# Residuals of three layer norms summed by identity matmuls in PSUM, and a scale folded into a weight

### Which function is being tuned?

```python
x = _layernorm(x + _L0_attn_ref(x, ...))   # linear attention, 16 heads of 8
x = _layernorm(x + _L0_ffn_ref(x, ...))    # blockwise FP4 quantize, gate/up/down, inner width 352
x = _layernorm(x + _L1_attn_ref(x, ...))   # softmax attention, window of 64, rotary
x = _layernorm(x + _L1_ffn_ref(x, ...))    # ternary weights, width 512, last: einsum(h, w3_w) * w3_s

def _layernorm(x, axis=-1, eps=1e-05):
    m = jnp.mean(x, axis=axis, keepdims=True)
    v = jnp.var(x, axis=axis, keepdims=True)
    return (x - m) / jnp.sqrt(v + eps)
```

### What does the change do?

The residual adds of the first three norms leave VectorE: the residual rows are multiplied by the identity on TensorE and accumulated onto the matmul's result in PSUM. The statistics and the rows are then read from PSUM, and the buffers `ln_a` and `ln_w` go. In the fourth norm the scale is multiplied into the turned weight `w3_T` once, before the loop, so that the multiply L758 goes and the add reads PSUM; the semaphore that the multiply raised is now raised by the small memset behind the statistics.

```diff
--- before.py
+++ after.py
@@ -132,8 +132,7 @@
         x2 = sb("x2", [P, NT, P])
         x3 = sb("x3", [P, NT, P])
         x_out = sb("x_out", [P, NT, P])
-        ln_a, ln_w = (sb(n, [P, NT, P]) for n in ("ln_a", "ln_w"))
-        ln_r = [ln_a, ln_a, ln_w, x_out]
+        ln_r = {3: x_out}
         ln_st = [sb(f"ln_st{k}", [P, NT, 6]) for k in range(4)]
         ln_mv = [sb(f"ln_mv{k}", [P, NT, 2]) for k in range(4)]
         ln_ve = sb("ln_ve", [P, 4, NT])
@@ -246,7 +245,7 @@
             ([f4_q[:, k * P:(k + 1) * P] for k in range(6, 9)], down_T[:, :, :]),
         ]
         EARLY_TURNS = 2
-        HH_TURNED = 5 + 2 * NK
+        HH_TURNED = W3_TURN = 5 + 2 * NK
         F4_TURN = len(turns) - 3
 
         SPLIT_TURN = 3
@@ -592,7 +591,11 @@
                     dst = turns[g][1]
                     if g % 2 == 1:
                         dve.wait_ge(w_turned, g + 1)
-                        dve.tensor_copy(dst, turned(g)).then_inc(w_dve, 1)
+                        if g == W3_TURN:
+                            dve.wait_ge(d_ffn, 16 * LOADS["ffn"])
+                            dve.tensor_tensor(dst, turned(g), s3_row[:, :].unsqueeze(1).to_broadcast([P, NK, P]), ALU.mult).then_inc(w_dve, 1)
+                        else:
+                            dve.tensor_copy(dst, turned(g)).then_inc(w_dve, 1)
                     if SPLIT_TURN <= g < SPLIT_TURN + len(lows):
                         dve.wait_ge(w_act if g % 2 == 0 else w_dve, g // 2 + 1)
                         low = lows[g - SPLIT_TURN].rearrange("p (k n) -> p k n", n=P)
@@ -607,24 +610,33 @@
             def norm_sums(i, k, z, resid, part=0):
 
                 at, tiles = 4 * (NORM_PARTS[k] * i + part), norm_tiles(k, part)
-                dve.tensor_tensor(ln_r[k][:, tiles, :], z, resid[:, tiles, :], ALU.add).then_inc(l_step[k], 1)
-                dve.wait_ge(l_step[k], at + 1)
-                for t in range(tiles.start, tiles.stop):
-                    last = dve.bn_stats(ln_st[k][:, t, :], ln_r[k][:, t, :])
-                last.then_inc(l_step[k], 1)
+                if resid is not None:
+                    dve.tensor_tensor(ln_r[k][:, tiles, :], z, resid[:, tiles, :], ALU.add).then_inc(l_step[k], 1)
+                    dve.wait_ge(l_step[k], at + 1)
+                    for t in range(tiles.start, tiles.stop):
+                        last = dve.bn_stats(ln_st[k][:, t, :], ln_r[k][:, t, :])
+                    last.then_inc(l_step[k], 1)
+                else:
+                    for t in range(tiles.start, tiles.stop):
+                        last = dve.bn_stats(ln_st[k][:, t, :], z[:, t - tiles.start, :])
+                        if t == tiles.start:
+                            last.then_inc(l_step[k], 1)
+                    last.then_inc(l_step[k], 1)
                 dve.wait_ge(l_step[k], at + 2)
-                dve.memset(ln_go[:, :], 0.0)
+                clear = dve.memset(ln_go[:, :], 0.0)
+                if k == 3:
+                    clear.then_inc(v["z3"], 1)
                 for t in range(tiles.start, tiles.stop):
                     last = dve.bn_aggr(ln_mv[k][:, t, :], ln_st[k][:, t, :])
                 last.then_inc(l_step[k], 1)
 
-            def norm_rows(i, k, dst, part=0):
+            def norm_rows(i, k, dst, z, part=0):
 
                 n, tiles = NORM_PARTS[k] * i + part, norm_tiles(k, part)
                 dve.wait_ge(l_step[k], 4 * n + 3)
                 dve.wait_ge(l_rstd[k], n + 1)
                 for t in range(tiles.start, tiles.stop):
-                    last = dve.tensor_scalar(dst[:, t, :], ln_r[k][:, t, :], ln_mv[k][:, t, 0:1], ln_rs[k][:, t:t + 1],
+                    last = dve.tensor_scalar(dst[:, t, :], z[:, t - tiles.start, :], ln_mv[k][:, t, 0:1], ln_rs[k][:, t:t + 1],
                                              ALU.subtract, ALU.mult)
                 last.then_inc(l_step[k], 1)
 
@@ -652,10 +664,10 @@
 
             def a_norm(j):
                 dve.wait_ge(p["za"], j + 1)
-                norm_sums(j, 0, by_tile(bank[1]), x_in)
+                norm_sums(j, 0, by_tile(bank[1]), None)
 
             def a_normed(j):
-                norm_rows(j, 0, x1)
+                norm_rows(j, 0, x1, by_tile(bank[1]))
 
             def a_quant(j):
                 dve.wait_ge(l_step[0], 4 * j + 4)
@@ -675,10 +687,10 @@
 
             def a_norm2(j):
                 dve.wait_ge(p["z2"], j + 1)
-                norm_sums(j, 1, by_tile(bank[DOWN_BANK]), x1)
+                norm_sums(j, 1, by_tile(bank[DOWN_BANK]), None)
 
             def a_normed2(j):
-                norm_rows(j, 1, x2)
+                norm_rows(j, 1, x2, by_tile(bank[DOWN_BANK]))
 
             def b_proj(i):
                 for n in range(2):
@@ -726,10 +738,10 @@
 
             def b_norm(i, half):
                 dve.wait_ge(p["zw"], 2 * i + half + 1)
-                norm_sums(i, 2, by_tile(bank[SUM_BANK[half]])[:, 0:NT // 2, :], x2, half)
+                norm_sums(i, 2, by_tile(bank[SUM_BANK[half]])[:, 0:NT // 2, :], None, half)
 
             def b_normed(i, half):
-                norm_rows(i, 2, x3, half)
+                norm_rows(i, 2, x3, by_tile(bank[SUM_BANK[half]])[:, 0:NT // 2, :], half)
 
             def c_turn(i):
                 dve.wait_ge(a["xTf"], i + 1)
@@ -755,18 +767,13 @@
             def c_out(i):
                 dve.wait_ge(p["zf"], i + 1)
                 dve.wait_ge(d_out, 16 * (i + 1))
-                dve.tensor_tensor(x_out[:, :, :], by_tile(bank[OUT_BANK]), s3_row[:, :].unsqueeze(1).to_broadcast([P, NT, P]),
-                                  ALU.mult).then_inc(v["z3"], 1)
-
-            def c_norm(i):
-                dve.wait_ge(v["z3"], i + 2)
-                norm_sums(i, 3, x_out[:, :, :], x3)
+                norm_sums(i, 3, by_tile(bank[OUT_BANK]), x3)
 
             STEPS = {"a_state": a_state, "a_scores": a_scores, "a_norm": a_norm, "a_normed": a_normed,
                      "a_quant": a_quant, "a_up": a_up, "a_quanth": a_quanth, "a_norm2": a_norm2, "a_normed2": a_normed2,
                      "b_proj": b_proj, "b_turnqk": b_turnqk, "b_max": b_max, "b_split": b_split, "b_out": b_out,
                      "b_norm": b_norm, "b_normed": b_normed, "c_turn": c_turn, "c_gate": c_gate, "c_hidden": c_hidden,
-                     "c_out": c_out, "c_norm": c_norm}
+                     "c_out": c_out}
             dve.wait_ge(zeroed, 2)
             dve.wait_ge(zeroed_v, 2)
             dve.wait_ge(d_x, 16)
@@ -883,8 +890,9 @@
             def a_norm(j):
                 pe.wait_ge(a["ya"], j + 1)
                 for t in range(NT):
-                    last = pe.matmul(bank[1][:, t * P:(t + 1) * P], yT_a[:, t * P:(t + 1) * P], out0_T[:, :],
-                                     start=True, stop=True)
+                    pe.matmul(bank[1][:, t * P:(t + 1) * P], yT_a[:, t * P:(t + 1) * P], out0_T[:, :],
+                              start=True, stop=False)
+                    last = pe.matmul(bank[1][:, t * P:(t + 1) * P], ident, x_in[:, t, :], start=False, stop=True)
                 last.then_inc(p["za"], 1)
 
             def a_turnq(j):
@@ -913,8 +921,9 @@
                 for t in range(NT):
                     pe.wait_ge(a["hqT"], NT * j + t + 1)
                     for k in range(3):
-                        last = pe.matmul(bank[DOWN_BANK][:, t * P:(t + 1) * P], hid4_T[:, t, k, :], down_T[:, k, :],
-                                         start=(k == 0), stop=(k == 2))
+                        pe.matmul(bank[DOWN_BANK][:, t * P:(t + 1) * P], hid4_T[:, t, k, :], down_T[:, k, :],
+                                  start=(k == 0), stop=False)
+                    last = pe.matmul(bank[DOWN_BANK][:, t * P:(t + 1) * P], ident, x1[:, t, :], start=False, stop=True)
                 last.then_inc(p["z2"], 1)
 
             def b_turn(i):
@@ -1044,8 +1053,9 @@
                 pe.wait_ge(v["yw"], 2 * i + half + 1)
                 for k in range(NT // 2):
                     t = half * NT // 2 + k
-                    last = pe.matmul(bank[SUM_BANK[half]][:, k * P:(k + 1) * P], yT_w[:, t * P:(t + 1) * P], a1_T[:, 3, :],
-                                     start=True, stop=True)
+                    pe.matmul(bank[SUM_BANK[half]][:, k * P:(k + 1) * P], yT_w[:, t * P:(t + 1) * P], a1_T[:, 3, :],
+                              start=True, stop=False)
+                    last = pe.matmul(bank[SUM_BANK[half]][:, k * P:(k + 1) * P], ident, x2[:, t, :], start=False, stop=True)
                 last.then_inc(p["zw"], 1)
 
             def c_turn(i):
```

### What does the profiler show before the change?

One profiled execution on the slowest core, in us unless ns is written; L12 is line 12 of the kernel. 1 busy time (PEld: TensorE's weight loads), 2 busy tenths in 40 slices (PEclk: granted clock), 3 DMA queues, 4 the chain that ended last, 5 costly groups with the idle time before them and its releaser, 6 DMA issues.

```text
span 924.6 us, 28466 instructions
## 1 busy us (share of the span) xinstructions
PE 711.9 (77%) x12787; PEld 558.5 (60%) x12787; DVE 539.8 (58%) x1057; ACT 331.4 (36%) x489; POOL 111.5 (12%) x139
## 2 busy tenths in 40 slices
PE   2555578998689978988689878987789877975685
PEld 1453456676467756676467656676567755762574
DVE  4255565766469455856477556846576647854331
ACT  1312143434235333534244424623344514520251
POOL 2000000121002100111002100210002101220021
PEclk9857697999899978999799979998799979995788
DMA  6000000000000000000000000000000000000000
GB/s 208 1 13 1 1 3 15 1 1 15 15 2 1 14 4 15 1 1 15 14 2 1 14 4 15 1 2 14 15 2 1 14 4 3 1 5 10 2 1 11
DMA packets 13496, 10.65 MB, mean 12 GB/s; under 512 B 753, under 2 KB 12097, under 8 KB 13377
## 3 DMA queue, kind: packets, MB, share of 16 engines
q1 hardware_dynamic: 13376, 8.74, 3.2%
HBM read 6.64 MB, written 2.10 MB: 9 GB/s over the span
## 4 chain that ended last, share of the span: by engine, by line
issue 41%; DVE 27%; PE 24%; POOL 4%; ACT 3%; SPq 1%; POOLq 0%; DMA 0%; DVEq 0%; ACTq 0%
PE quad L1089 3%; DVE shared L573 3%; PE quad L916 2%; DVE hid_q L576 2%; POOL ln_rs L387 2%; DVE hh_nat L574 2%; PE quad L1082 2%; PE quad L1078 2%; PE quad L1079 2%; DVE rope_c L723 2%; DVE q_amax L565 2%; DVE hh_nat L568 2%; DVE ln_st L613 1%; DVE hid_f L749 1%; DVE q_sc L566 1%
## 5 line engine op out<-in xcount | busy, mean ns | idle before, releaser
L710 DVE TENSOR_REDUCE max_w<-quad 128x16 f32<-128x1536 f32 x32 | 56.2, 1756 | 56.2 <-PE quad L970 56.0
L385 POOL TENSOR_TENSOR ln_ve<-ln_mv,eps 128x4 f32<-128x4 f32 (+1 forms) x40 | 7.9, 197 | 643.2 <-DVE ln_mv L618 643.2
L392 POOL TENSOR_TENSOR hid_f<-shared,hid_f 128x512 fp32r<-128x512 f32 x32 | 44.6, 1394 | 132.9 <-ACT hid_f L507 132.7
L1082 PE MATMUL bank<-hid_f,hh_T 128*128 128x512 f32 x128 | 50.9, 398 | 0.4 <-POOL hid_f L392 0.4
L1078 PE MATMUL quad<-hid_f,hh_T 128*128 128x512 f32 x128 | 51.1, 400 | 0.0
L1078 PE MATMUL bank<-hid_f,hh_T 128*128 128x512 f32 x128 | 50.7, 396 | 0.0
L1079 PE MATMUL bank<-hid_f,hh_T 128*128 128x512 f32 x128 | 50.0, 391 | 0.0
L1082 PE MATMUL quad<-hid_f,hh_T 128*128 128x512 f32 x128 | 49.9, 390 | 0.0
L1079 PE MATMUL quad<-hid_f,hh_T 128*128 128x512 f32 x128 | 49.8, 389 | 0.0
L993 PE MATMUL quad<-qT_w,shared_w 32*128 32x96 f32 (+2 forms) x1024 | 36.9, 289 | 16.1 <-ACT hh_nat L498 14.9
L458 ACT ACTIVATE shared<-bank 32x512 f32<-32x512 f32 x32 | 18.8, 588 | 84.8 <-PE bank L819 84.2
(11 more groups left out here) (220 smaller groups left out, 1789.6 us busy)
## 6 DMA issues: line engine op xcount, KB each, us to landing
x_in<-in_L_attn_X_dram SPq DMA_DIRECT2D x8, 256.0 KB, 2.8
hh_nat<-in_L_ffn_h_w_dram SPq DMA_DIRECT2D x2, 1024.0 KB
out_dram<-x_out SPq DMA_DIRECT2D x8, 256.0 KB, 2.4
shared_w<-in_L_ffn_w_w_dram SPq DMA_DIRECT2D x2, 256.0 KB
cst<-in_consts_dram SPq DMA_DIRECT2D x1, 436.0 KB, 3.6
x<-in_L_ffn_w_w_dram SPq DMA_DIRECT2D x1, 256.0 KB
yT_w<-in_L_attn_w_attn_dram SPq DMA_DIRECT2D x1, 192.0 KB, 2.6
shared_w<-in_L_ffn_w_down_dram SPq DMA_DIRECT2D x1, 176.0 KB, 2.5
```

The costliest lines, as they stand in the source:

```text
L392: nc.gpsimd.tensor_tensor(hid_f[1][:, 1, o, :], h_f[:, o, :], hid_f[1][:, 0, o, :], ALU.subtract).then_inc(g_lo, 1)
L710: dve.tensor_reduce(max_w[:, t, :, :], by_head(quad).rearrange("p r m k n -> p r m (k n)"), AX.X, ALU.max, negate=True).then_inc(v["max"], 1)
L1082: last = pe.matmul(ps, w[:, 0, k, :], x[:, 1, k, :], start=False, stop=(k == NK - 1))
```

### How long did it take before?

| what | value |
|---|---|
| median of 3 runs (lowest to highest) | 929.98 us (927.47 to 939.68) |
| the profiled execution's own time, and its span | 926.77 us, 924.6 us |
| TensorE matmul (PE), busy | 711.9 us, 77% of the span, 12787 instructions |
| TensorE weight load (PEld), busy | 558.5 us, 60% |
| VectorE (DVE), busy | 539.8 us, 58%, 1057 instructions |
| ScalarE (ACT), busy | 331.4 us, 36% |
| GpSimd (POOL), busy | 111.5 us, 12% |
| chain that ended last, by engine | issue 41%, DVE 27%, PE 24%, POOL 4%, ACT 3% |
| granted TensorE clock, mean | 0.881 |

### Did it help?

Run time went up by 0.67%.

The changed kernel takes 933.88 us (median; 928.99 to 943.78), the kernel before 927.91 us (922.59 to 939.68), each measured twenty times. The ratio is 1.0067, 95% interval 1.004 to 1.0094: slower by 4 to 9 us. The profiled execution's span is 929.3 us beside 924.6 us.

What follows compares the result with a forecast made beforehand. It took a chain passing between engines, mostly held by TensorE where the change acts, as the bound. 2.3 us in each of seven passes, 16 us, plus about 1 us, less 0.7 us, gave some 16 us more: 945 us, range 932 to 957.

Steps and rivals of the forecast that it cites:

- the first norm's added matmuls: First norm, between L886 and the scores L993: eight more TensorE instructions cost 0.9 to 1.7 us, taken as 1.2 us.
- the second's: Second norm, behind L916: eight more TensorE instructions in a run of matmuls cost 0.9 us a pass.
- the third's: Third norm: four instructions a half cost 0.45 to 0.7 us, a 0.42 us add goes; about 0.1 us a half.
- the 2.68 us of the prediction: Second norm, L916: time read for 24 TensorE instructions, 0.11 us each, the better of two paces used for pricing.
- The lost adds: VectorE's adds, 0.69 us twice and 0.42 us twice a pass: the first norm's does not pay for its added matmuls.
- The way to 915 us: Whole loop: added matmuls fall into TensorE's waits, lost adds, 2.2 us a pass, all come off the chain; 915 us.
- so nothing is given back: Start of next pass, behind the second norm: TensorE has 1.92 us of issue, no wait for VectorE; no gain.
- The first half pass: Half pass counted beside the seven passes: about 1 us more.
- The last pass's 0.7 us: Loop's end: L758 goes, but TensorE does not wait for it, so only the last pass gains 0.7 us.

### Why the prediction had the direction and missed the size

The prediction was 945 us, some 16 us slower; measured were 933.88 us, 6 us slower (ratio 1.0067, interval 1.004 to 1.0094). The main cause of the slowdown is the added residual matmuls on TensorE: with them alone left out the changed kernel took 923.2 us, 10.7 us less, and that is below the kernel before (927.5 us beside it, ratio 0.9959, 0.9928 to 0.9989).

Point by point:

- The prices were near. The prediction put 1.2 us on the first norm's added matmuls, 0.9 us on the second's and 0.2 us net on the third's, 2.3 us a pass. The stages grew by 0.91, 0.89 and 0.24 us, 2.04 us a pass, as means of two profiled executions of each kernel. At full clock one norm's eight instructions cost 0.9 us: the first norm changed alone took 1.98 us for sixteen where eight take 1.08 us. That the first norm's 1.2 us is near is luck: it was taken between two paces of TensorE, 0.11 and 0.22 us an instruction, which were its two clock levels. At full clock the changed kernel took 2.36 to 2.38 us there in five of fourteen passes, some 1.3 us over 1.08 us, since a stop without a releaser fell between the new matmuls. (The 24 instructions at the second norm took 2.84 us by the trace, not the 2.68 us of the prediction; the price hardly moves by it.)
- The lost adds paid little, as said. At the second norm TensorE is busy until the last layer, and its stage is 16.3 us with the add and without it; behind the first norm the stage up to the softmax's first reciprocal is 10.16 us at full clock either way. Only at the third norm VectorE's add is on the chain, worth 0.65 us a pass against 0.90 us of matmuls. The way to 915 us, in which all lost adds come off the chain, was not there.
- The step that failed is "so nothing is given back" at the start of the next pass. It looked only for a wait for VectorE and took the pace of TensorE's own instructions there as fixed. Before, the granted clock fell to 0.50 (the 1.2 GHz level) within the start of six of seven passes, behind 1.4 to 2.0 us without an instruction (4.8 us ahead of the first pass), and the stage took 12.2 to 12.5 us; after, it stayed at 1.00 (2.4 GHz) in six of seven, and the stage took 10.8 us with the same instructions. A second profile of each kernel showed the same counts. That gave back 1.14 us a pass. The stage behind it was another 0.60 us shorter, but not by the clock alone as far as is shown: its mean clock rose from 0.78 to 0.84, and its stops without a releaser shrank from 2.78 to 2.07 us a pass.
- By the prices alone, 2.04 us in seven passes less 0.7 us at the end, the change would have cost 13.6 us. In the profiled executions what was given back left some 0.3 us a pass. The measured 6 us over the whole execution is nearer to 0.9 us a pass; single executions of the kernel before lay up to 26 us apart (914.83 to 940.4), so profiles carry the lengths of stages and the medians carry the total.
- The first half pass, put at 1 us more, showed nothing that can be told from noise: the first pass began at 109.84 and 112.80 us before, at 109.19 and 112.31 us after. The last pass's 0.7 us was there: from the last layer's first matmul to the end 12.82 us became 12.10 us.

The clock's gain is not only that of two profiles: the mean granted clock was 0.893 to 0.914 in the twenty executions of the changed kernel (mean 0.91) and 0.862 to 0.905 in forty of the kernel before (mean 0.88). Why it stays up is not settled. At the start of the passes no one part is needed for it: the first or the second norm changed alone kept it up in five of seven starts, the kernel with the matmuls left out in four, and the scale's fold alone in none (12.4 to 12.5 us). But in those kernels it fell more in other stages, and their mean over ten to twelve executions was the old 0.88; only the whole change had more. The idle time ahead of the start does not tell the cases apart: the clock fell behind 1.43 us in a pass before and stayed up behind 1.95 us in a pass after. Whether added work as such keeps it up is not shown: with every residual matmul issued twice the mean clock was 0.88 again and the time 998 us, 64 us more. 22 us of these came at the start of the passes, where TensorE stopped for another 1.8 to 2.0 us inside the first transposes of six passes, and in five of them the clock fell behind it. No run held the clock still, so its share is read from stages and was not isolated.

The rows that VectorE now reads from PSUM take 404 to 406 ns each where 342 to 344 ns were taken from SBUF. The Trainium skill's "VectorE: DVE Perf Modes", section "Why PSUM operands drop a tier", says that any PSUM operand caps the perf mode, for fp32 at 1x; these rows are slower from PSUM, by some 60 ns for a 128x128 tile, which agrees.

### What carries over to other kernels?

An add moved to TensorE is paid in TensorE's time: two instructions and, at full clock, 0.22 us for each fp32 tile of 128x128, against 0.17 us a tile of VectorE's add. It can pay only where VectorE holds the chain and TensorE would wait; here even the one place where VectorE held the chain gained 0.65 us a pass for 0.90 us of matmuls. Before adding up what a change costs, look at the granted clock of every stage: one that runs at half clock before can run at full clock after with no edit to it. Where a clock that moves is in play, profile both kernels twice and compare stages at equal clock before believing a sum.

### What did the runs show of the hardware?

- TensorE stops some four times a pass with no releaser in the profile, at the same places of the code each pass: 4.4 to 6.9 us in all of some 103 us in every pass behind the first, the kernel with doubled matmuls left aside. The traces show what these stops go with: each of the 258 that are longer than 0.2 us, in the passes of all nine profiles, ended 1.2 to 1.7 us after the end of a 16 KB transfer of the DMA queue that carries instructions, of which a pass has 14 or 15. So TensorE seems to wait for its own code there; no run tested it by moving code alone.
- The stop at the pass's first matmul was 1.4 to 2.0 us wherever the loop went back, and there was none where the loop ended and the same code followed. The Trainium skill's "Runtime: NRT & Kernel Launch", section "Instruction fetch mechanics", says that a taken branch breaks the sequential prefetch of instructions; the stop behind the loop's branch agrees.
- With every residual matmul issued twice, twelve more matmuls (24 instructions) in each pass, a fifth such stop came into the start of the pass, 1.8 to 2.0 us, and the time rose by 64 us where the matmuls' own price, an estimate from the stages at full clock, was 21 us.
- Statistics of a 128x128 tile read from PSUM cost about as much as from SBUF: 285 to 288 ns beside 281 to 285 ns.
